# Row sums of the adjacency matrix: from ScalarE over a second copy to ones columns in a matmul

## The edit

The second copy of adj, its loads and its sums on ScalarE go. The tiles of h in SBUF become 258 wide: the last two columns are set once, to 1 in the hi part and to 0 in the lo part. p1 then multiplies 258 columns, and column 256 of each PSUM bank holds the row sum. VectorE takes one reciprocal per tile, from PSUM, after that tile's matmuls. The buffers in SBUF are also laid down in another order.

```diff
-def build(nc, xT, x, adjT, adj, w0, w1, w2, w3, b0, b1, b2, b3, out):
+ONES = 2
+def build(nc, xT, x, adjT, w0, w1, w2, w3, b0, b1, b2, b3, out):
-        adj_rows = sb("adj_rows", [P, T, N], F32)
-        h_hi, h_lo = pair("h", [P, T, F])
+        h_hi, h_lo = pair("h", [P, T, F + ONES])
...
-            sp.dma_start(adj_rows[:, :, :], adj[0]).then_inc(rows_loaded, DMA)
...
-                sp.wait_ge(rows_ready, i * T)
-                sp.dma_start(adj_rows[:, :, :], adj[i]).then_inc(rows_loaded, DMA)
...
-                        mm = three_passes(pe, bank_b[j][:, 0:F],
+                        mm = three_passes(pe, bank_b[j][:, 0:F + ONES],
...
             p0(FIRST, None, None)
+            pe.wait_ge(ones_set, 2 * T)
             p1(FIRST)
...
-            def row_sum(nxt, j):
-                if j == 0:
-                    act.wait_ge(rows_loaded, at(nxt, DMA, DMA))
-                act.activation(adj_rows[:, j, :], adj_rows[:, j, :], ACT.Copy,
-                               accum_out=rows[:, j:j + 1]).then_inc(rows_ready, 1)
...
-            for j in range(T):
-                row_sum(FIRST, j)
...
-            for j in range(T):
-                row_sum(second, j)
...
-                        dve.wait_ge(rows_ready, at(new, T, T))
-                        dve.reciprocal(inv_rows[:, :], rows[:, :]).then_inc(inv_ready, 1)
                     if a < T:
                         dve.wait_ge(p1_done, at(new, T, a + 1))
+                        dve.reciprocal(inv_rows[:, a:a + 1], bank_b[a][:, F:F + 1]).then_inc(inv_ready, 1)
...
                     if a < T:
-                        if a == 0:
-                            dve.wait_ge(inv_ready, at(new, 1, 1))
+                        dve.wait_ge(inv_ready, at(new, T, a + 1))
                         dve.scalar_tensor_tensor(v1[:, a, :], bank_b[a][:, 0:F], inv_rows[:, a:a + 1], xb[:, a, :],
...
             dve.memset(eps_col[:, :], EPS).then_inc(eps_set, 1)
+            for j in range(T):
+                dve.memset(h_hi[:, j, F:F + ONES].bitcast(F32), 1.0).then_inc(ones_set, 1)
+                dve.memset(h_lo[:, j, F:F + ONES].bitcast(F32), 0.0).then_inc(ones_set, 1)
```

More of the change, by code:

```diff
@@ L49, in build @@
         w_hi, w_lo = pair("w", [P, 4, KF, F])
+        xT_hi, xT_lo = pair("xT", [P, KF, N])
         adj_hi, adj_lo = pair("adj", [P, RING, T, N])
+        h_hi, h_lo = pair("h", [P, T, F + ONES])
         x1_hi, x1_lo = pair("x1", [P, T, F])
[L52 to L58, removed]
         g_hi, g_lo = pair("g", [P, KF, N])
         x2_hi, x2_lo = pair("x2", [P, KF, N])
+        s2_hi, s2_lo = pair("s2", [P, T, F])
         x3_hi, x3_lo = pair("x3", [P, KF, N])
         s3_hi, s3_lo = pair("s3", [P, T, F])
-        h_hi, h_lo = pair("h", [P, T, F])
         xb = sb("xb", [P, T, F], F32)
@@ L70, in build @@
         y = sb("y", [P, T, F], F32)
-        rows = sb("rows", [P, T], F32)
+        inv_rows = sb("inv_rows", [P, T], F32)
         stats1 = sb("stats1", [P, T, 6], F32)
@@ L75, in build @@
         moments2 = sb("moments2", [P, T, 2], F32)
+        std1 = sb("std1", [P, T], F32)
         std2 = sb("std2", [P, T], F32)
@@ L89, in build @@
         adj_loaded = [sem(f"adj_half{n}_loaded") for n in range(2)]
-        rows_loaded = sem("rows_loaded")
-        rows_ready = sem("rows_ready")
         stored = sem("stored")
         eps_set = sem("eps_set")
+        ones_set = sem("ones_set")
         w_hi_ready = sem("w_hi_ready")
@@ L380, in h @@
                     act.wait_ge(p0_done, at(new, T, j + 1))
-                    copy_hi(h_hi[:, j, :], bank_b[j][:, 0:F]).then_inc(h_hi_ready, 1)
+                    copy_hi(h_hi[:, j, 0:F], bank_b[j][:, 0:F]).then_inc(h_hi_ready, 1)
             def s2(old):
@@ L433, in x3, with norm2 @@
                 relu_split(p5_done, old, f, b2_col, x3_hi, x3_hi_ready)
-            def norm2(old, nxt=None, tiles=range(T)):
+            def norm2(old, tiles=range(T)):
                 for j in tiles:
@@ L440, in norm2 @@
                                    bias=eps_col[:, :]).then_inc(std2_ready, 1)
-                    if nxt is not None:
-                        row_sum(nxt, j)
             def step(new, last=False, ahead=True):
@@ L456, in step @@
                 if not last:
-                    norm2(old, nxt)
+                    norm2(old)
                     h(nxt)
@@ L500, in _ @@
                 step((TURNS - 1, r), last=r == RING, ahead=r < RING - 1)
-            norm2(before(LAST), tiles=range(0, 2))
+            norm2(before(LAST), range(0, 2))
             s2(LAST)
-            norm2(before(LAST), tiles=range(2, 3))
+            norm2(before(LAST), range(2, 3))
             x3(LAST, 0)
             x3(LAST, 1)
-            norm2(before(LAST), tiles=range(3, T))
+            norm2(before(LAST), range(3, T))
             s3(LAST)
@@ L531, in h @@
                     dve.wait_ge(h_hi_ready, at(new, T, j + 1))
-                    sub_hi(h_lo[:, j, :], bank_b[j][:, 0:F], h_hi[:, j, :]).then_inc(h_split, 1)
+                    sub_hi(h_lo[:, j, 0:F], bank_b[j][:, 0:F], h_hi[:, j, 0:F]).then_inc(h_split, 1)
             def s2(old):
@@ L750 @@
         "adjT": adj.reshape(NB, P, T, P, T).transpose(0, 3, 4, 2, 1).reshape(NB, P, T, N),
-        "adj": adj.reshape(NB, P, T, N),
     }
```

## The program it belongs to

```python
num_neighbours = adj.sum(axis=-1, keepdims=True)
h  = adj @ (x @ W + b) / num_neighbours
x  = layernorm(x + h)
y  = relu(adj @ (x @ W1) + b1)
y  = relu(adj @ (y @ W2) + b2)
y  = adj @ (y @ W3) + b3
out = layernorm(x + y)
```

## Baseline

| what | value |
|---|---|
| median of 3 runs | 559.61 us (559.05 to 559.72) |
| the profiled execution | 559.72 us, span 557.9 us |
| PE busy | 538.9 us, 97% |
| DVE busy | 352.6 us, 63% |
| ACT busy | 311.5 us, 56% |
| POOL busy | 198.3 us, 36% |
| HBM read | 51.64 MB |
| DMA in the first slice of 40 | 277 GB/s |
| ACT row sums (L375), 64 activations | 39.4 us, 617 ns each |
| ACT accumulator reads (L375), 64 | 12.0 us, 188 ns each |
| DVE reciprocal of 128x4 (L554), 16 | 2.7 us, 169 ns each |
| DVE v from bank_b (L563), first start | 21.30 us |

### One profiled run, no edit

One profiled execution on the slowest core, in us unless ns is written; L12 is line 12 of the kernel. 1 busy time (PEld: TensorE's weight loads), 2 busy tenths in 40 slices (PEclk: granted clock), 3 DMA queues, 4 the chain that ended last, 5 costly groups with the idle time before them and its releaser, 6 DMA issues.

```text
span 557.9 us, 10565 instructions
## 1 busy us (share of the span) xinstructions
PE 538.9 (97%) x3648; PEld 497.4 (89%) x3648; DVE 352.6 (63%) x1026; ACT 311.5 (56%) x773; POOL 198.3 (36%) x216
## 2 busy tenths in 40 slices
PE   3899999999999999999999999999999999999996
PEld 3778998989989898998989999898998989899885
DVE  4486575666747566574756657576674756657555
ACT  4366546665564665547566555666556566553532
POOL 0330807236090532708144180723509063261000
PEclk9789999999999999999999999999999999999999
DMA  8823061250705216070330706024070521500002
GB/s 277 270 77 151 0 215 52 72 194 0 265 0 165 98 47 216 0 261 2 117 146 12 251 0 229 35 82 181 0 263 0 179 85 54 211 1 39 0 1 76
DMA packets 21829, 60.31 MB, mean 108 GB/s; under 512 B 2224, under 2 KB 11184, under 8 KB 19760
## 3 DMA queue, kind: packets, MB, share of 16 engines
q1 hardware_dynamic: 21664, 59.78, 30.5%
q10 hardware_dynamic: 144, 0.26, 0.1%
HBM read 51.64 MB, written 8.39 MB: 108 GB/s over the span
## 4 chain that ended last, share of the span: by engine, by line
PE 91%; DVE 3%; ACT 3%; DMA 2%; issue 1%; SPq 0%; DVEq 0%
PE bank_a L156 15%; PE bank_a L157 15%; PE bank_a L158 15%; PE bank_b L156 15%; PE bank_b L158 15%; PE bank_b L157 15%; DMA adj_raw<-in_adjT 1%; DMA xT_raw<-in_xT 1%; ACT adj_hi L351 0%; DVE adj_lo L513 0%; ACT adj_rows L375 0%; DVE v L563 0%; DVE stats L571 0%; ACT x_hi L418 0%; ACT bank_a L420 0%
## 5 line engine op out<-in xcount | busy, mean ns | idle before, releaser
L701 POOL TENSOR_TENSOR adj_lo<-adj_raw,adj_hi 128x512 fp32r<-128x512 f32 x56 | 70.8, 1298 | 277.4 <-ACT adj_hi L351 277.4
L513 DVE TENSOR_TENSOR x_lo<-bank_a,x_hi 128x512 fp32r<-128x512 f32 x64 | 44.3, 692 | 68.2 <-ACT bank_a L420 68.2
L156 PE MATMUL bank_b<-h_hi,adj_hi 128*128 128x256 f32 x256 | 72.2, 282 | 4.1 <-DVE h_lo L513 3.4
L395 ACT ACTIVATE std<-moments,eps_col 128x1 f32<-128x1 f32 x64 | 18.9, 295 | 98.3 <-DVE moments L579 98.3
L156 PE MATMUL bank_b<-s_hi,adj_hi 128*128 128x256 f32 x256 | 71.8, 280 | 0.9 <-DVE s_lo L513 0.9
L158 PE MATMUL bank_b<-h_hi,adj_lo 128*128 128x256 f32 x256 | 71.8, 280 | 0.0
L157 PE MATMUL bank_b<-h_lo,adj_hi 128*128 128x256 f32 x256 | 71.8, 280 | 0.0
L157 PE MATMUL bank_b<-s_lo,adj_hi 128*128 128x256 f32 x256 | 71.4, 279 | 0.0
L158 PE MATMUL bank_b<-s_hi,adj_lo 128*128 128x256 f32 x256 | 71.4, 279 | 0.0
L694 POOL TENSOR_TENSOR x1b<-x,b_all 128x256 f32<-128x256 f32 x64 | 46.1, 760 | 28.7 <-DVE x L567 19.9
L418 ACT ACTIVATE x_hi<-bank_a,b_col 128x512 fp32r<-128x512 f32 x64 | 43.6, 682 | 20.3 <-PE bank_a L158 18.8
(11 more groups left out here) (72 smaller groups left out, 1598.3 us busy)
## 6 DMA issues: line engine op xcount, KB each, us to landing
adj_raw<-in_adjT SPq DMA_DIRECT2D x32, 512.0 KB, 5.6
adj_rows<-in_adj SPq DMA_DIRECT2D x16, 1024.0 KB, 8.3
xT_raw<-in_xT SPq DMA_DIRECT2D x32, 256.0 KB, 6.0
x_raw<-in_x SPq DMA_DIRECT2D x16, 512.0 KB, 6.6
out_y<-y SPq DMA_DIRECT2D x15, 512.0 KB, 2.9
w_raw<-in_w SPq DMA_DIRECT2D x3, 256.0 KB, 8.2
out_y<-y SPq DMA_DIRECT2D x4, 128.0 KB, 1.9
w_raw<-in_w ACTq DMA_DIRECT2D x1, 256.0 KB, 2.6
```

The source lines that it names most:

```text
L156: pe.matmul(acc, st[0], mv[0], start=start, stop=False)
L395: act.activation(std1[:, j:j + 1], moments1[:, j, 1:2], ACT.Sqrt, bias=eps_col[:, :]).then_inc(std1_ready, 1)
L513: return dve.tensor_tensor(lo, full, hi.bitcast(F32), ALU.subtract)
L701: pool.tensor_tensor(adj_lo[:, s, k, :], adj_raw[:, k, :], adj_hi[:, s, k, :].bitcast(F32), ALU.subtract).then_inc(adj_split, 1)
```

## Forecast, written ahead of the run

TensorE was taken to bound the kernel. Head savings of 3 + 0.7 us, less 0.7 for columns and 0.3 for reciprocals, gave 2.7; with 1.3 for the clock, 4.0 us: 555.6 us, 80% range 552.8 to 558.4.

## On the chip

Slower: a run takes 1.3% more time than it did.

The changed kernel takes 566.73 us (median, 566.22 to 567.36) against 559.66 us for the kernel before beside it: a ratio of 1.0127, 95% interval 1.0109 to 1.0144. The forecast was 555.6 us, 552.8 to 558.4.

What follows compares the result with a forecast made beforehand.

Steps and rivals of the forecast that it cites:

- in the middle TensorE never waits, so only the columns added to its matmuls count there: Middle: TensorE busy 34.5 of 34.5 us, so dropped row sums and reads buy nothing; added columns cost 0.7 us.
- a column costs 0.44 ns, so two cost 0.9 ns a matmul: p1 in the middle: about 0.44 ns a column, so 768 matmuls with 2 more columns each cost 0.7 us.
- The way to the slower side: p1: 258 columns with rows of h 1,032 bytes apart cost 10 ns more each, 7.7 us, about 564 us; slower 0.12.
- the second batch's xT (x transposed, the input of p0) comes 3 us earlier, since 1 MB less stands ahead of it: Head: without 1 MB of adj rows queued ahead, xT lands near 16 us, not 19.1, saving 3 us.
- the 3 + 0.7 + 1.3 us credited to the head: Head: 3 us from earlier xT, 0.7 from dropped second row sums, 1.3 from a shorter stretch at clock 0.50.
- the second row sums, 2.44 us of the chain ahead of g: Head: the second batch's row sums leave the chain ahead of g, saving 0.7 us of TensorE idle at 36 to 38 us.
- 1.3 us from a shorter stretch at half clock: From 26 us on: fewer gaps may shorten TensorE's stretch at clock 0.50; 1.3 us credited, up to 3 possible.
- Reciprocals: VectorE: 64 for 16, about 0.17 us each, absorbed by slack in the middle; 0.3 us lost in the head's serial chain.

## Afterwards

### Why the prediction was wrong

The main cause of the 7.1 us lost: the change moves TensorE's operands in SBUF, and in this kernel that alone changes the interval between matmuls. With only the buffers of the old kernel moved to the new places, h's rows 1,032 bytes apart (row sums still on ScalarE, 256 columns), it took 566.77 us, against 566.73 for the whole change and 559.6 without. A step of the loop, in which each of the eight products of a batch runs once, went from 33.08 to 33.56 us there, and to 33.59 with the whole change. Some 0.3 us of that is p1 (adjacency times h, 48 matmuls) and 0.19 us the other seven products.

- **Forecast: in the middle TensorE never waits, so only the columns added to its matmuls count there.** The first half was right: 34.50 us busy of 34.50 before and after. The failing step was to take the pace of its matmuls as given. The change was read as 2 more columns in 768 matmuls, 0.7 us in all; the same diff reorders the buffer declarations, and that was not priced. The seven untouched products of a step went from 27.64 to 27.83 us together: 0.19 x 14 loop intervals = 2.7 us. Some got faster (p7, adjacency times s3, 5.65 to 5.44 us), others slower (p0, x times W, 2.73 to 2.88). With the changed kernel's buffers put back in the old order all seven returned to within 0.02 us of their old times, and the kernel took 562.63 us.
- **Forecast: a column costs 0.44 ns, so two cost 0.9 ns a matmul.** In p1 a matmul came every 113.3 ns before and every 120 ns after on average, 6.7 ns more; 768 of them make 5.1 us. The spacing of h's rows, 1,032 bytes for 1,024, explains most of it: in the old kernel that alone took p1 from 5.44 to 5.71 us a step and the kernel to 563.89 us. At that spacing the two columns themselves cost about what was forecast, 5.73 to 5.76 us in the new layout and 5.71 to 5.73 in the old one. Whether 258 columns would be slow at every spacing is open: with rows 2,048 bytes apart they still took 5.69 us, but 256 columns were not run so.
- **The way to the slower side** had been named: matmuls of 258 columns with rows 1,032 bytes apart, at 10 ns more each, for 564 us. Its direction and kind were right and its price near (6.7 ns). It had too small a chance (slower 0.12), and it left out the other buffers, which brought the rest.
- **Forecast: the second batch's xT (x transposed, the input of p0) comes 3 us earlier, since 1 MB less stands ahead of it.** It landed at 19.1 us in both traces. That this one pair shows nothing is chance: with the row sums left out of the old kernel and nothing else changed it landed at 18.1 us, and over ten traces its split began at 18.6 to 19.6 us with the row loads and at 17.4 to 19.1 without. That kernel without row sums took 558.68 us for 559.59: 0.9 us gained of the 3 + 0.7 + 1.3 us credited to the head. The xT was issued at 12.5 us before, after adj was split, and took 6.6 us from there. The step that failed was to take the whole first megabyte as delay: it had been issued at 3.7 us and had landed by 13.9, only 1.4 us behind the issue of the xT.
- **Forecast: the second row sums, 2.44 us of the chain ahead of g (the result of p2, adjacency times x1, split for p3), also go, for 0.7 us.** They went, but VectorE's split of adj ran beside them and ended at 37.1 us before and 36.9 after. From the last hi part of x1 to the start of g's split it took 7.07 us before (30.47 to 37.54) and 6.55 after (30.22 to 36.77), so this term was 0.5 us. Taking one engine off such a chain gives only its lead over the next.
- **Forecast: 1.3 us from a shorter stretch at half clock.** TensorE kept 1.00 at 26 to 28 us where it had 0.50, but the change is not shown to be the reason: an old kernel with row sums, its buffers moved by 64 bytes, also kept 1.00 there, and the changed kernel with its buffers put back had 0.50. In the trace after the change TensorE then stood idle for 0.99 us of 36 to 38 behind VectorE, and the head ended 0.54 us earlier in all.
- **Reciprocals**, 64 for 16, cost nothing in the loop, as forecast; the row sums and 17 MB of reads taken off it bought nothing there, as forecast: without them the old kernel's step stayed at 33.08 us.

The Trainium skill, page "SBUF — State Buffer", section "Who interferes with whom", gives TensorE two independent read ports, one for the moving operand and one for the weights, and says that it never waits on anyone. Nothing here shows another engine slowing it: in the old kernel with xT, g, x2, x3, s3 and h moved down by 64 bytes, p1's intervals are 120 ns throughout, whatever VectorE, ScalarE or a DMA does. But the places of the buffers do slow it, as the 566.77 us show. The Trainium skill, page "TensorE: Matmul & The Clock Gate", section "Back-to-back issue gap", has N/2.4 + 2.5 ns for an isolated matmul at full clock. An estimate by it is 109 ns for 256 columns and 0.8 ns for two more; the traces have 113.3 to 120 ns, and 6.7 ns more.

What stays open is the rule. The pace is not a function of one product's two addresses: p7 reads adj and s3, which the change leaves where they were (by the declared sizes the same bytes lie ahead of them), and yet went from 117.8 to 113.3 ns a matmul. In each trace some neighbouring products share a pace, so what ran before seems to count. That the reads of weights and moving operand meet is a guess that no run here tests; nor is it excluded that the other engines' accesses to the moved buffers take part. Nor was it tried which single buffer to move.

### What to carry to other kernels

On a kernel bound by TensorE, compare start-to-start intervals product by product, not busy shares or durations: a window that is full on both sides hid a change of 1.5% in the step. Treat the order of SBUF declarations and the row pitch of a tile (the bytes from one row of it to the next) as part of the kernel; when a diff adds or removes a buffer, hold the other operands in place with dummies, and only then judge the change. Before crediting a removed load, ask whether the next transfer was waiting in the queue or for its own issue, and read the head of a kernel from several executions: here its end varied by 1.7 us among kernels that load the same.

### What the hardware showed that I had not expected

- Moving xT, g, x2, x3, s3 and h down by 64 bytes costs 10.95 us of 559.4 (ratio 1.0191).
- At a granted clock of 1.00, 256-column matmuls came at 113.3, 117.8 or 120 ns and 512-column ones at 226.7 or 233 to 234 ns, each kept through most or all of a product. An exception is p3 in the new layout, whose 512-column matmuls came at 225 to 232 ns.
- With h's rows 1,032 bytes apart, p1 has no constant interval: they run from 112 to 129 ns in a pattern that repeats in every step to 1 to 3 ns, and average 118.9 to 120. With 258 columns and rows 2,048 bytes apart the pattern has five matmuls: 116, 119, 118, 119 and 121 ns.
